# One 512-column value group per step, between the two score pairs, in a fused attention and expert kernel

**Profiler page.** One profiled execution on the slowest core, in us unless ns is written; L12 is line 12 of the kernel. 1 busy time (PEld: TensorE's weight loads), 2 busy tenths in 40 slices (PEclk: granted clock), 3 DMA queues, 4 the chain that ended last, 5 costly groups with the idle time before them and its releaser, 6 DMA issues.

```text
span 681.1 us, 10565 instructions
## 1 busy us (share of the span) xinstructions
PE 591.9 (87%) x4002; PEld 255.6 (38%) x4002; DVE 492.6 (72%) x961; ACT 373.6 (55%) x520; POOL 123.2 (18%) x119
## 2 busy tenths in 40 slices
PE   2766546888889999999959999999599999999996
PEld 1544322344444434443414344434143434333332
DVE  7879159799967787788737877887287778888240
ACT  1546320111246666667626676676266766766896
POOL 7455223771000000000000000000000000047730
PEclk9968757899999999999969999999699999999999
DMA  5959969910000000001950000019500000011231
GB/s 131 165 169 155 181 192 170 165 52 13 11 6 16 17 15 13 20 13 36 119 65 16 14 13 18 16 35 118 67 15 16 13 16 16 15 33 43 56 94 32
DMA packets 49222, 40.40 MB, mean 59 GB/s; under 512 B 6580, under 2 KB 41908, under 8 KB 49172
## 3 DMA queue, kind: packets, MB, share of 16 engines
q1 hardware_dynamic: 47123, 35.50, 29.6%
q0 software_dynamic: 2048, 4.23, 2.4%
HBM read 23.35 MB, written 16.07 MB: 58 GB/s over the span
## 4 chain that ended last, share of the span: by engine, by line
PE 65%; DVE 13%; DMA 10%; SPq 4%; ACT 3%; issue 3%; POOL 1%; ACTq 0%; DVEq 0%
PE PS L946 18%; PE PS L792 16%; PE PS L931 14%; DVE MXP L631 6%; DMA U<-slot_x 6%; PE PS L901 5%; DMA split_scr<-U 4%; PE PS L896 3%; PE PS L864 3%; ACT U L522 2%; SPq L268 2%; PE PS L906 2%; PE PS L916 1%; DVE U L712 1%; DVE U L711 1%
## 5 line engine op out<-in xcount | busy, mean ns | idle before, releaser
L631 DVE TENSOR_REDUCE MXP<-PS 128x1 f32<-128x512 f32 x512 | 336.6, 688 | 114.5 <-PE PS L792 114.0
L522 ACT ACTIVATE U<-PS 128x1024 f32<-128x1024 f32 x256 | 252.3, 1022 | 91.8 <-PE PS L931 86.2
L792 PE MATMUL PS<-KS,QS 96*128 96x512 bf16 x512 | 197.7, 394 | 26.0 <-DVE MXP L631 19.8
L946 PE MATMUL PS<-U 128*32 128x256 f32 x2048 | 160.3, 392 | 0.4 <-ACT U L522 0.4
L931 PE MATMUL PS<-QS,KS 99*128 99x512 bf16 x512 | 152.5, 382 | 1.5 <-ACT U L522 0.9
L792 PEld LDWEIGHTS PS<-KS,QS 96*128 96x128 bf16 x512 | 50.0, 98 | 144.2 <-DVE MXP L631 90.6
L420 POOL COPY U<-VALL 128x544 f32 (+1 forms) x8 | 5.3, 664 | 434.2 <-PE PS L946 434.1
L946 PEld LDWEIGHTS PS<-U 128*32 128x32 f32 x2048 | 42.4, 108 | 79.9 <-issue 74.1
L931 PEld LDWEIGHTS PS<-QS,KS 99*128 99x128 bf16 x512 | 47.9, 99 | 62.2 <-issue 15.5
L901 PE MATMUL PS<-WGU,U 128*128 x82 | 43.7, 615 | 0.0
L503 ACT ACTIVATE U<-PS 128x256 f32<-128x256 f32 x41 | 15.7, 384 | 48.7 <-PE PS L906 48.7
(11 more groups left out here) (112 smaller groups left out, 505.5 us busy)
## 6 DMA issues: line engine op xcount, KB each, us to landing
split_scr<-U SPq DMA_DIRECT2D x16, 384.0 KB, 5.3
QS<-split_scr SPq DMA_DIRECT2D x24, 256.0 KB, 12.8
KS<-split_scr SPq DMA_DIRECT2D x24, 256.0 KB, 14.4
slot_x<-ZER SPq DMA_DIRECT2D x1, 2795.0 KB, 22.1
U<-slot_x SPq DMA_DIRECT2D x43, 65.0 KB, 1.8
slot_y<-U SPq DMA_DIRECT2D x41, 64.0 KB, 1.5
RES<-in_x_dram SPq DMA_DIRECT2D x8, 256.0 KB, 3.1
out_dram<-RES SPq DMA_DIRECT2D x3, 512.0 KB, 5.1
```

The costliest lines, as they stand in the source:

```text
L522: nc.scalar.activation(PR[:, (v % 2) * 2 + hp], PS[:, 2 * hp:2 * hp + 2, :], ACT.Exp, scale=SCALE).then_inc(p_done, 1)
L631: nc.vector.tensor_reduce(MXP[:, slot, row, j % 2:j % 2 + 1], PS[:, 4 + j % 2, :], AX.X, ALU.max).then_inc(a_max, 1)
L792: mm(PS[:, 4 + kh, :], QS[0:KR, par, head, qt * P:(qt + 1) * P], KS[0:KR, par, head, kh * CH:(kh + 1) * CH], start=True, stop=True).then_i ...
L946: last = mm(PS[j * VM:(j + 1) * VM, 6, q], VST[:, g, kt, j, :], PR[:, (u % 2) * 2 + j // 2, j % 2, q], start=(kt == 0 and part == 0), stop ...
```

**Timings so far.**

| | before |
|---|---|
| median of 3 runs | 683.93 us (682.51 to 684.29) |
| profiled execution, its span | 682.79 us, 681.1 us |
| TensorE matmul busy | 591.9 us (87%) |
| VectorE busy | 492.6 us (72%) |
| ScalarE busy | 373.6 us (55%) |
| value matmuls (L946) | 2048 records, 160.3 us, mean 392 ns |
| score pairs (L931) | 512 records, 152.5 us, mean 382 ns |
| maximum blocks (L792) | 512 records, 197.7 us, mean 394 ns |

**Computes.**

```python
# x: (4, 1024, 128); 8 heads of 16; xn = layernorm(x)
scores = jnp.einsum('bqhd,bkhd->bhqk', q, k) / DH ** 0.5
attn = jax.nn.softmax(scores, axis=-1)
out = jnp.einsum('bhqk,bkhd->bqhd', attn, v)
...
x = x + attention(xn) + ffn(xn)      # ffn: top-1 of 8 experts, and a shared expert
```

**Patch.** The values of a step become one group of four matmuls of 512 columns in place of two groups of 256. It stands in gap 1, between the two score pairs, which move to gaps 0 and 2; gap 3 has a block and no scores or values. The waits ahead of the values are the same.

```diff
-            def values(b, u, part):
+            def values(b, u):
                 g, qh, kt = u // (2 * TB), u // TB % 2, u % TB
-                q = slice(part * (CH // 2), (part + 1) * (CH // 2))
-                if part == 0:
-                    if kt == 0 and b * 4 + u // TB:
-                        pe.wait_ge(o_ev, b * 4 + u // TB)
-                    if kt == 0 and qh == 0:
-                        pe.wait_ge(vst_done, b * G + (g + 1))
-                    pe.wait_ge(p_done, b * (2 * UPB) + (2 * u + 2))
+                if kt == 0 and b * 4 + u // TB:
+                    pe.wait_ge(o_ev, b * 4 + u // TB)
+                if kt == 0 and qh == 0:
+                    pe.wait_ge(vst_done, b * G + (g + 1))
+                pe.wait_ge(p_done, b * (2 * UPB) + (2 * u + 2))
                 for j in range(HG):
-                    last = mm(PS[j * VM:(j + 1) * VM, 6, q], VST[:, g, kt, j, :], PR[:, (u % 2) * 2 + j // 2, j % 2, q],
-                              start=(kt == 0 and part == 0), stop=(kt == TB - 1 and part == 1))
-                if part == 1:
-                    last.then_inc(pv_done, 1)
+                    last = mm(PS[j * VM:(j + 1) * VM, 6, :], VST[:, g, kt, j, :], PR[:, (u % 2) * 2 + j // 2, j % 2, :],
+                              start=(kt == 0), stop=(kt == TB - 1))
+                last.then_inc(pv_done, 1)
...
-                        if gap < 2:
-                            scores(b, u + 1, gap)
-                        else:
-                            values(b, u, gap - 2)
+                        if gap % 2 == 0:
+                            scores(b, u + 1, gap // 2)
+                        if gap == 1:
+                            values(b, u)
                         write_misc(b, use, ix, n)
```

**After the run.** Slower: a run takes 1.8% more time than it did.

The kernel became slower: 693.9 us (692.76 to 694.94, 4 runs) against 683.22 us before in the same comparison; ratio 1.0181, 95% interval 1.0146 to 1.0216. The profiled execution took 692.76 us, its span is 691.0 us (681.1 us before). TensorE's busy time fell from 591.9 to 578.2 us while the span rose by 9.9 us.

A forecast was written before the change was run, and what follows sets the result against it. TensorE was taken to bound the middle, with VectorE's maxima close behind, and ScalarE's exponentials the last 20 steps. A 10 us gain and a 10 us loss nearly cancel, leaning slightly slower: 685 us, range 674 to 694.

The forecast's parts named there:

- a gain of 10 us in the middle: Middle stretch: of up to 0.23 us saved per step, about 0.09 us is kept in 108 steps, 10 us gained.
- a loss of 10 us in the last stretch: Last 20 steps, without blocks: a step grows from 2.17 to 2.7 us, about 0.5 us each, 10 us lost.
- the ring: Last 20 steps: signals 0.06, values 1.0, second score pair 0.6 and exponential 1.02 follow one another, 2.7 us per step.
- the merged group takes 1.0 us: Values of each step: one merged group holds TensorE 1.0 us, against 1.14 us for two separate halves.
- one wait, for VectorE's maxima: Middle: unevenly spaced blocks wait for 0.69 us maxima, losing most of the gain where no other work fills between steps.
- the strongest way to a faster kernel: Middle: expert tiles' transposes fill the gaps, 108 steps keep 0.2 us each, 21 us against 10 lost: 673 us; faster 0.36.

**Why the prediction was right and wrong.**

The forecast was 685 us within 674 to 694, slightly slower: a gain of 10 us in the middle and a loss of 10 us in the last stretch. The kernel took 693.9 us. The loss came about as forecast, the gain not at all: that the time still lies just inside the range is owed to the width of the range.

**The cause of the slowdown: the order of the last 20 steps.** There the maxima have run ahead and are done, so no blocks are left, and ScalarE's two exponentials per step set the pace if they can follow each other. With the values between the score pairs they cannot: the values need the second exponential of the step, the second score pair stands behind the values in TensorE's program, and the next second exponential needs that pair. The chain shows the ring: values 1.07, score pair 0.55, exponential 1.03 us, 2.72 us per step against 2.09 us before. The stretch behind the last maximum work grew from 43.85 to 54.99 us. Putting the score pairs ahead of the values in these 20 steps alone, and leaving the other 108 steps as changed, brought the kernel to 683.34 us, ratio 1.0003 to the kernel before (0.9984 to 1.0022), with 43.83 us in that stretch. So the loss is in those steps, and all else that the change did comes to nothing within 0.2%. The prediction had forecast this ring at 2.7 us and 10 us in all; 11.1 us were measured.

**Right: the merged group takes 1.0 us.** It was worked out from two halves that took 1.00 us back to back, and measured 1.00 us to the next block, against 2 x 0.57 us for halves with a block after each. What saves is that the halves stand together, not that an instruction has 512 columns: two halves of 256 columns side by side between the score pairs made the kernel 695.36 us, ratio 1.018, the same as the change's 1.0181. In the trace a block followed by values holds TensorE 0.31 to 0.32 us and one followed by a score pair or another block 0.22 us, so each turn to the values and back costs something. The Trainium skill, TensorEngine Tiling (Array Packing), section Tiling Modes, states that a change of tiling mode drains the engine; the profile's rows show the values on tiles of 128x32 and the blocks and score pairs on the full width of 128, and the 0.1 us agrees with it, but no run separates that from other reasons.

**Wrong: the gain of 10 us, 0.09 us kept in each of the 108 steps with blocks.** The middle kept nothing. From the first to the last gate and up matmul of an expert tile it took 387.54 us against 387.92, but the profile of a kernel with the same code there shows 385.32, so the 0.4 us are within the spread. Of the 38 stretches from one tile to the next, the 34 away from the changes of batch element add up to the same in those two profiles (336.88 and 336.87 us). In the kernel before, they took 335.36 us: a loss of 1.5 us. Two steps with a tile went from 7.94 to 8.08 us (17 stretches). Three steps with one tile went from 11.53 to 11.35 us in six stretches and to 11.78 us in five; the six others, which also transpose maxima, went from 12.69 to 12.21 and from 11.82 to 11.98 us, three of each.

The step that failed is the reckoning of the waits that take the gain back. The prediction had one wait, for VectorE's maxima, and only where no expert work fills the gap between steps; for steps with a tile it even named a gain of 0.2 us as the strongest way to a faster kernel. In the steps with a tile a second wait came up, for ScalarE, which the prediction had put at nothing without a reason. Before, the tile's first stage (down projection of the last tile, transpose of the new one's rows) stood behind a half of the values, some time after the second score pair. After, it comes right behind that pair, and ScalarE evacuates it only after the pair's exponential of 1.02 us, so that the gate and up matmuls start 1.70 us after the pair ends. TensorE stands idle 0.29 us ahead of them, and they hold the chain for 1.12 us instead of 0.86; one block more waits for a maximum, some 0.2 us. Added up from its pieces in the chain, TensorE's work in two such steps would take about 7.3 us in the new order without these waits, against 7.94 before (an estimate: values 1.98, score pairs 1.72, blocks 1.96, gate and up 0.86, the tile's other matmuls 0.78 us); the three together take that saving back and a little more. The Trainium skill, PSUM — Partial Sum Buffer, section Engine vs sequencer instructions, states that ScalarE's queue is strictly first in, first out; the trace agrees: the evacuations of that tile begin at 391.89 us, behind the exponential that began at 390.97 us, although the matmuls that they read were over by 391.5 us.

**Right in mechanism, too small in size: VectorE's maxima as the next limit.** The prediction expected unevenly spaced blocks to wait for maxima where no tile fills the gap, and to lose most of the gain there. In the 12 steps with blocks behind the last tile they lost all of it: 3.14 us per step against 3.09, with a maximum of 0.70 us in the chain. In the steps with a tile most of the same wait is hidden behind ScalarE's. With the tile's first stage moved ahead of the second pair, the wait for ScalarE vanished and two steps with a tile fell to 7.92 us, but now the chain had a 0.70 us maximum between two blocks, and the kernel still took 691.61 us.

**The gain was there for another place.** With the merged group behind both score pairs the kernel took 675.25 us, ratio 0.9886 (0.9854 to 0.9918): the middle was 7.9 us shorter than before and the last stretch unchanged at 43.98 us. Two steps with a tile took 7.81 us against 7.94 and three steps with one tile 11.09 against 11.53 (eleven stretches), while the steps with blocks and no tile gained nothing (3.15 us against 3.09). How much of the gain comes from fewer turns between blocks and values and how much from the expert tiles' changed neighbours was not separated.

**What to carry to other kernels.**

Before work is placed between two halves of a two-buffer exchange, write down the ring that it closes: if A waits for the exponential, and the next score pair stands behind A in the program, A's whole time enters the period, however well it fits in stages where other engines are slower. Look for the stage where the filler work has run out; here 20 of 128 steps made all of the loss. And follow each result in its reader's program order too: an evacuation queued right behind a long instruction waits for it, although its own engine is far from busy.

**What was not expected of the hardware.**

Two adjacent groups of float32 value matmuls, 16 records of 256 columns, took 1.00 us in the chain, and 8 records of 512 columns 0.99 to 1.00 us; the same halves with a block behind each took 0.57 us apiece. The gate and up matmuls held the chain for 1.12 us instead of 0.86 us when they started from the wait for ScalarE: in the timeline of the kernel after, their weight loads begin at 392.64 us, with the matmul at 392.65 us, where before they had begun 0.2 us ahead of it (394.12 and 394.33 us).
